# A feed-forward part on 1024-token tiles with streamed weight blocks, 512-column products, a one-instruction gelu and joined down sums

## What was changed

A tile has 1024 tokens, and there are four. The pairs of tile and weight block are walked in 11 visits: a visit keeps one tile's seven matrices in SBUF for several blocks, whose weights are loaded one half block at a time into two slots. A unit is half a block of one tile, so there are 128. Its seven products are 512 columns wide, the down sums of the two units of a block are joined in one PSUM group of six matmuls, and every block's down sums are added to the tile's rows. Gelu is one ScalarE instruction on each half; the product with up is one VectorE instruction on each half. Blocks 3 to 15 are unpacked one unit (eight VectorE operations) per feed-forward unit, in the first 78 units. The core of the diff:

```diff
-TILE = 512
+TILE = 1024
...
-    NQ = TILE // P
-    GB = 2
-    NG = NCP // GB
-    NS = 2 * GB
+    NE = TILE // TOK
     NM = 7
+    AHEAD_MATS = 4
...
+            h_ahead = [sb("h_ahead0", [P, AHEAD_MATS, 2, 2, HALF], F32R)]
+            h_once = sb("h_once", [P, NM - AHEAD_MATS, 2, 2, HALF], F32R)
+            h_ahead.append(sb("h_ahead1", [P, AHEAD_MATS, 2, 2, HALF], F32R))
+            d_slot = [sb(f"d_slot{j}", [P, 2, 2, D], F32R) for j in range(2)]
...
-            gate_val = sb("gate_val", [P, 2, 2, HALF], F32)
-            up_val = sb("up_val", [P, 2, HALF], F32)
-            gate_sq = sb("gate_sq", [P, 2, HALF], F32)
-            inter = sb("inter", [P, 2, HALF], F32)
-            inter_parts = sb("inter_parts", [P, 2, 2, TILE], F32R)
-            d_slot = [sb(f"d_slot{j}", [P, 2, 2, 256], F32R) for j in range(NS)]
-            h_in = [first_tile, sb("h_in1", [P, NM, 2, 2, HALF], F32R)]
-            acc = [sb(f"acc{k}", [P, 2, 2, D], F32) for k in range(2)]
...
+            gate = sb("gate", [P, 2, HALF], F32)
+            up = sb("up", [P, 2, HALF], F32)
+            inter_parts = sb("inter_parts", [P, 2, 2, 2, HALF], F32R)
+            acc = sb("acc", [P, 2, NE, D], F32)
+            down = [ps(f"down{i}", [P, D], F32) for i in range(4)]
+            bank_a = [ps(f"bank_a{i}", [P, HALF], F32) for i in range(2)]
+            bank_b = ps("bank_b", [P, HALF], F32)
+            bank_c = ps("bank_c", [P, HALF], F32)
...
-        H_B11, H_B21, H_B22, H_T1, H_T2, H_T3, H_T4, H_B12 = range(NM + 1)
+        H_B11, H_B21, H_T2, H_T3, H_T1, H_B22, H_T4, H_B12 = range(NM + 1)
+
+
+        VISITS = [(0, range(0, 3)), (1, range(0, 3)), (2, range(0, 3)), (3, range(0, 7)), (2, range(3, 7)), (1, range(3, 7)),
+                  (0, range(3, 13)), (1, range(7, 16)), (2, range(7, 16)), (3, range(7, 16)), (0, range(13, 16))]
+        STEPS = [(v, block) for v, (_, blocks) in enumerate(VISITS) for block in blocks]
+        NV, NB2 = len(VISITS), len(STEPS)
+        assert sorted((VISITS[v][0], block) for v, block in STEPS) == [(s, block) for s in range(NF) for block in range(NCP)]
+        FIRST = [m == 0 or STEPS[m - 1][0] != STEPS[m][0] for m in range(NB2)]
+        LAST = [m == NB2 - 1 or STEPS[m + 1][0] != STEPS[m][0] for m in range(NB2)]
+        NU = 2 * NB2
+        FIRST_HALF, SECOND_HALF = 0, 1
+
+        def mat(v, h):
+            return h_ahead[v % 2][:, h] if h < AHEAD_MATS else h_once[:, h - AHEAD_MATS]
...
+            def load_gate_up(n):
+                block = STEPS[n // 2][1]
+                sp.dma_start(gu_slot[n % 2][:].bitcast(F32), w_scr[block, n % 2]).then_inc(gu_ld[n % 2], 16)
+
+            def load_down(m):
+                sp.dma_start(d_slot[m % 2][:].bitcast(F32), d_scr[STEPS[m][1]].rearrange("p n v k h -> p n v (k h)")).then_inc(d_ld[m % 2], 16)
+
+            def load_mat(v, h):
+                sp.dma_start(mat(v, h).bitcast(F32), h_scr[VISITS[v][0], :, h]).then_inc(h_ld[h], 16)
+
+            def load_acc(v, q):
+                sp.dma_start(acc[:, q], out_tiles[VISITS[v][0], :, q]).then_inc(acc_ld[q], 16)
+
+            def store_acc(v, q):
+                sp.dma_start(out_tiles[VISITS[v][0], :, q], acc[:, q]).then_inc(acc_stored[q], 16)
...
+            def turn_acc(m, q):
+
+                v = STEPS[m][0]
+                sp.wait_ge(acc_added, 8 * m + (4 if q == SECOND_HALF else 8))
                 passed()
...
+                store_acc(v, q)
+                if v + 1 < NV:
+                    sp.wait_ge(acc_stored[q], (v + 1) * 16)
+                    passed()
+                    load_acc(v + 1, q)
+
+            blocks_loaded = 1
+            for n in range(1, NU):
+                m, j = divmod(n, 2)
+                v = STEPS[m][0]
+
+                sp.wait_ge(p4_full, n)
                 passed()
...
+                if n + 1 < NU:
+                    if STEPS[(n + 1) // 2][1] >= blocks_loaded:
+                        blocks_loaded += 1
+                        weights_stored(blocks_loaded)
+                    load_gate_up(n + 1)
+                if j == 0:
+                    if m >= 2:
+                        sp.wait_ge(down_full, 8 * (m - 1))
+                        passed()
+                    load_down(m)
+                    if m >= 2 and LAST[m - 2]:
+                        turn_acc(m - 2, FIRST_HALF)
+                elif m >= 1 and LAST[m - 1]:
+                    turn_acc(m - 1, SECOND_HALF)
+
+                since = n - 2 * next(k for k in range(NB2) if STEPS[k][0] == v)
+                if v + 1 < NV and 1 <= since <= AHEAD_MATS:
+                    load_mat(v + 1, since - 1)
+                if j == 1 and LAST[m] and v + 1 < NV:
+                    for h, full in ((H_T1, p5_full), (H_B22, p3_full), (H_T4, p4_full)):
+                        sp.wait_ge(full, n + 1)
+                        passed()
+                        load_mat(v + 1, h)
...
-                for n, (lhsT, rhs) in enumerate(pairs):
-                    ins = pe.matmul(bank[:, 0:HALF], lhsT, rhs, start=(start and n == 0), stop=(n == len(pairs) - 1), skip_group_check=True)
...
+            def product(n, bank, w, h, start=True):
+                v = STEPS[n // 2][0]
+                if n % 2 == 0 and FIRST[n // 2]:
+                    pe.wait_ge(h_ld[h], (v + 1) * 16)
+                for c in range(2):
+                    for i, (u, part) in enumerate(THREE):
+                        ins = pe.matmul(bank[:], gu_slot[n % 2][:, w, u, c * P:(c + 1) * P], mat(v, h)[:, c, part, :],
+                                        start=(start and c == 0 and i == 0), stop=(c == 1 and i == 2), skip_group_check=True)
                 return ins
...
+            def down_chunk(m, k):
+
+                q, e = (SECOND_HALF, k) if k < NE else (FIRST_HALF, k - NE)
+                turn = 8 * m + k
+                if k == 0:
+                    pe.wait_ge(d_ld[m % 2], (m // 2 + 1) * 16)
+                if k % NE == 0:
+                    pe.wait_ge(inter_ready[q], 2 * m + 2)
+                if turn >= 4:
+                    pe.wait_ge(acc_added, turn - 3)
+                bank = down[turn % 4]
+                for j in range(2):
+                    for i, (u, part) in enumerate(THREE):
+                        ins = pe.matmul(bank[:], inter_parts[:, j, u, q, e * P:(e + 1) * P], d_slot[m % 2][:, j, part, :],
+                                        start=(j == 0 and i == 0), stop=(j == 1 and i == 2))
+                ins.then_inc(down_full, 1)
...
+            def ffn_unit(n):
+
+                m, j = divmod(n, 2)
+                a = bank_a[n % 2]
+
+                def down_of_last_block(k):
+                    if m >= 1:
+                        down_chunk(m - 1, NE * j + k)
+
+                pe.wait_ge(gu_ld[n % 2], (n // 2 + 1) * 16)
+                if n >= 2:
+                    pe.wait_ge(gelu_done[SECOND_HALF], n - 1)
+                product(n, a, W_A11, H_B11).then_inc(p1_full, 1)
+                if n >= 1:
+                    pe.wait_ge(gate_added[FIRST_HALF], n)
+                product(n, bank_c, W_A12, H_B21).then_inc(p2_full, 1)
                 pe.wait_ge(p1_copied, n + 1)
-                product(bank_a[j % 2], j, par, W_S2, H_T2, start=False).then_inc(p6_full, 1)
-                if j >= 1 or not first:
-                    pe.wait_ge(up_first, n)
-                product(bank_b, j, par, W_S3, H_T3).then_inc(p7_full, 1)
-                if do_down:
-                    down_piece(behind, jd, 1, first_down)
+                product(n, a, W_S2, H_T2, start=False).then_inc(p6_full, 1)
+                down_of_last_block(0)
+                if n >= 1:
+                    pe.wait_ge(up_added[FIRST_HALF], n)
+                product(n, bank_b, W_S3, H_T3).then_inc(p7_full, 1)
+                down_of_last_block(1)
                 pe.wait_ge(p6_copied, n + 1)
-                product(bank_a[j % 2], j, par, W_S1, H_T1, start=False).then_inc(p5_full, 1)
-                if do_down:
-                    down_piece(behind, jd, 2, first_down)
-                    down_piece(behind, jd, 3, first_down)
+                product(n, a, W_S1, H_T1, start=False).then_inc(p5_full, 1)
+                down_of_last_block(2)
+                down_of_last_block(3)
                 pe.wait_ge(p5_copied, n + 1)
-                product(bank_a[j % 2], j, par, W_S4, H_B22, start=False).then_inc(p3_full, 1)
-                pe.wait_ge(up_second, n + 1)
-                product(bank_b, j, par, W_A22, H_T4, start=False).then_inc(p4_full, 1)
-
-            def ffn_tile(g, pair, par):
-                for j in range(NS):
-                    ffn_step(g, pair, par, j)
-
-            NPAIR = NF // 2
-            for j in range(NS):
-                if j == 2:
-                    for name in ("h2", "h3"):
-                        evacuated(pe, BEHIND, name)
-                ffn_step(0, 0, 0, j, first=True)
-            ffn_tile(0, 0, 1)
-            with pe.Fori(1, NPAIR) as p:
```

(284 more changed lines are left out.)

168 lines of the change are left out of this document (11 added, 157 removed).

## The computation

```python
def dequant_nvfp4(W_packed, scales, block=32):
    low, high = W_packed & 15, W_packed >> 4 & 15
    vals = NVFP4_LUT[jnp.stack([low, high], axis=-1).reshape(N, -1)]
    return (vals.reshape(N, K // block, block) * scales[:, :, None]).reshape(N, K)

xt = x.reshape(4096, 512)                       # after the adapted 512x512 projection
Wg, Wu = dequant(gate), dequant(up)             # [4096, 512]
Wd = dequant(down)                              # [512, 4096]
gate = jnp.einsum('th,nh->tn', xt, Wg)
up = jnp.einsum('th,nh->tn', xt, Wu)
gelu = jnp.tanh(0.7978845608028654 * (gate + 0.044715 * gate ** 3)) * gate * 0.5 + gate * 0.5
out = x + jnp.einsum('tn,hn->th', gelu * up, Wd)
```

## Baseline

| what | value |
|---|---|
| median of 3 runs | 2799.06 us |
| span of the profiled execution | 2793.0 us |
| PE, DVE, ACT, POOL busy share of the span | 95%, 78%, 44%, 36% |
| chain that ended last: PE, DVE, issue, ACT | 78%, 15%, 4%, 2% |
| gate and up matmuls, 128x256 (L881, banks a, b and c) | x6144, x3072, x1536 |
| down matmuls, 128x512 (L889) | x3072 |
| DVE low part, 128x512 from two operands (L1434) | x256, 796 ns each |
| ACT copy of the high part, 128x512 (L1132) | x256, 633 ns each |
| DMA, mean rate over the span | 215 GB/s |

### Its profile

The page is one execution under the profiler, slowest core; times in us unless marked ns, Lnnn a source line. Parts: engine busy times, 40 slices in busy tenths (PEclk is TensorE's granted clock), DMA queues, the critical chain, the costliest instruction groups (busy, mean ns, idle before and its releaser), DMA issues.

```text
span 2793.0 us, 54312 instructions
## 1 busy us (share of the span) xinstructions
PE 2661.9 (95%) x19200; PEld 2441.9 (87%) x19200; DVE 2176.9 (78%) x3724; ACT 1226.9 (44%) x2425; POOL 993.3 (36%) x1189
## 2 busy tenths in 40 slices
PE   5899989999799999999999999999999999999998
PEld 4787878888699999999999999999999999999998
DVE  6877787877578888888888888888888888755555
ACT  4444545445344444444444444444444444444443
POOL 3454444534324343433434353433344343200000
PEclk9999999999999999999999999999999999999999
DMA  3223223232776697678667766966786586657452
GB/s 117 90 87 102 88 99 98 87 104 76 283 270 237 221 360 264 222 267 318 243 242 297 275 242 235 365 235 225 264 340 239 211 338 256 248 199 288 182 202 76
DMA packets 197576, 599.87 MB, mean 215 GB/s; under 512 B 21224, under 2 KB 80488, under 8 KB 185200
## 3 DMA queue, kind: packets, MB, share of 16 engines
q1 hardware_dynamic: 162160, 496.89, 48.7%
q0 software_dynamic: 35328, 101.82, 9.8%
HBM read 417.83 MB, written 180.75 MB: 214 GB/s over the span
## 4 chain that ended last, share of the span: by engine, by line
PE 78%; DVE 15%; issue 4%; ACT 2%; POOL 0%; SPq 0%; DMA 0%; DVEq 0%; ACTq 0%; POOLq 0%
PE bank_a L881 22%; PE down L889 22%; PE bank_b L881 12%; PE proj L711 11%; PE bank_c L881 6%; DVE inter L1427 2%; DVE inter L1418 1%; PE scores L751 1%; DVE lut_line L1215 1%; PE pv L776 1%; PE scores L760 1%; DVE inter_parts L1434 1%; ACT inter L1128 1%; DVE probs L1308 1%; DVE hs L1242 1%
## 5 line engine op out<-in xcount | busy, mean ns | idle before, releaser
L881 PEld LDWEIGHTS bank_a<-h_in,gu_slot 128*128 128x128 f32 x6144 | 855.1, 190 | 70.7 <-ACT copy_p L1164 5.7
L881 PE MATMUL bank_a<-h_in,gu_slot 128*128 128x256 f32 x6144 | 898.2, 282 | 2.8 <-ACT copy_p L1164 2.8
L889 PE MATMUL down<-d_slot,inter_parts 128*128 128x512 f32 x3072 | 837.4, 394 | 2.0 <-DVE inter_parts L1434 2.0
L889 PEld LDWEIGHTS down<-d_slot,inter_parts 128*128 128x128 f32 x3072 | 529.0, 190 | 69.1 <-DVE inter_parts L1434 2.4
L881 PE MATMUL bank_b<-h_in,gu_slot 128*128 128x256 f32 x3072 | 456.5, 284 | 20.0 <-DVE up_val L1440 20.0
L592 POOL TENSOR_TENSOR lut_v<-lut_v,signed_scale 128x512 f32<-128x512 f32 x96 | 124.1, 1292 | 880.0 <-DVE lut_v L1231 880.0
L881 PEld LDWEIGHTS bank_b<-h_in,gu_slot 128*128 128x128 f32 x3072 | 404.4, 192 | 27.8 <-DVE up_val L1440 27.8
L1166 ACT ACTIVATE gate_val<-bank_a 128x256 f32<-128x256 f32 x256 | 98.1, 383 | 428.7 <-PE bank_a L881 428.7
L1414 DVE TENSOR_TENSOR up_val<-bank_b,copy_p 128x256 f32<-128x256 f32 x256 | 108.2, 423 | 206.0 <-PE bank_b L881 206.0
L1434 DVE TENSOR_TENSOR inter_parts<-inter,inter_parts 128x512 fp32r<-128x512 f32 x256 | 203.7, 796 | 33.7 <-ACT inter_parts L1132 33.7
L881 PE MATMUL bank_c<-h_in,gu_slot 128*128 128x256 f32 x1536 | 226.6, 284 | 0.0
(11 more groups left out here) (123 smaller groups left out, 3677.4 us busy)
## 6 DMA issues: line engine op xcount, KB each, us to landing
h_in<-h_scratch SPq DMA_DIRECT2D x64, 3584.0 KB, 12.9
acc<-out SPq DMA_DIRECT2D x64, 1024.0 KB, 5.4
out<-acc SPq DMA_DIRECT2D x64, 1024.0 KB, 4.3
gu_slot<-w_scratch SPq DMA_DIRECT2D x32, 1792.0 KB, 10.3
w_scratch<-w_parts POOLq DMA_DIRECT2D x96, 512.0 KB, 6.7
h_scratch<-h_out SPq DMA_DIRECT2D x32, 896.0 KB, 5.0
d_scratch<-w_parts POOLq DMA_DIRECT2D x32, 512.0 KB, 3.2
d_slot<-d_scratch SPq DMA_DIRECT2D x32, 512.0 KB, 16.9
```

The lines of the kernel that those rows point to most:

```text
L881: ins = pe.matmul(bank[:, 0:HALF], lhsT, rhs, start=(start and n == 0), stop=(n == len(pairs) - 1), skip_group_check=True)
L889: ins = pe.matmul(down[tc][:].rearrange("p (k h) -> p k h", k=2), inter_parts[:, j % 2, u, tc * P:(tc + 1) * P], d_slot[j][:, :, v, :], st ...
```

## Forecast, written ahead of the run

TensorE was taken to bound the feed-forward part: 2799 us, less 78 us for cheaper wide matmuls, plus 49 us of waits (39 for GpSimd, 10 for tile changes and start), gives 2770 us, range 2725 to 2825.

## On the chip

The kernel needs nearly the same time, 0.49% less.

The changed kernel takes 2784.97 us (median of 4 runs) against 2798.46 us: a ratio of 0.9951, interval 0.9937 to 0.9965, or 13.5 us less. 29 us were forecast (2799 to 2770 us).

What follows compares the result with a forecast made beforehand.

Steps and rivals of the forecast that it cites:

- The cost of a unit: Feed-forward part on TensorE: 42 + 24 matmuls of 512 columns at 0.231 us, 15.25 us a unit, 1952 us for 128.
- The wait for GpSimd: VectorE waits twice a block for GpSimd's gate-and-up unit; 26 waits at 1.5 us of TensorE waiting, 39 us.
- Start and changes of tile: Ten changes of tile and the later start of the feed-forward part were put at 10 us together.
- The strongest way to be slower: GpSimd's 19.2 us holds VectorE, and TensorE with it, 5 us at 26 waits: 130 us, near 2861 us; slower had 0.20.
- the 49 us that the prediction gave them: Waits added to the forecast: 39 us for VectorE's waits for GpSimd, 10 us for tile changes and later start.
- the 2030 us reckoned: Feed-forward part before the change: 256 steps, each 7.94 us early and 7.98 us late, about 2030 us.
- Two readings: From the profile before: a 512-column matmul at 0.232 us, and a late feed-forward step at 7.98 us.
- Gelu off the path: Shorter gelu on ScalarE in the feed-forward part is off the path and counts nothing.

## Review

### Why the prediction was wrong: the wait was found, and priced at less than half

The main cause of the small gain: 512-column products save TensorE 79 us, and 70 us of them go back into waits, nearly all because VectorE now waits for GpSimd's unpacking ahead of work that TensorE needs. In the spans (2793.0 and 2784.1 us) the feed-forward part took 2040 us before, 256 steps of 7.79 us (1994 us) and 46 us of waits. After it takes 2031 us: 128 units of 14.96 us (1915 us) and 116 us of waits, 88 of them from 800 to 2000 us (22 before), 19 ahead of that, 8 behind it.

- **The cost of a unit** was taken as 66 matmuls at 0.231 us, 15.25 us. They took 0.2267 us, 14.96 us, 37 us less over 128 units. The down matmul's 0.232 us of before belonged to its place beside 256-column products: with the products cut in halves six took 1.38 to 1.39 us again, with all of them wide 1.36 us. Cut products made a unit 15.59 us, so that 128 took as long as the 256 steps before, and the kernel 42 us slower: the width carries this gain.
- **The wait for GpSimd was the step that failed, by its size.** The prediction had VectorE wait twice in each of 13 blocks and priced each wait at 1.5 us of TensorE's time, 39 us. There were 24 such waits between 800 and 2000 us, and TensorE lost 88 us there: 56 us idle and some 32 us in slower matmuls, most of it by the clock. VectorE waited 3.4 us each time on average (82.7 us in all), and TensorE stood idle for 2.3 us of it. The chain behind the wait (product with up, high part, copy of the first product) was longer than usual too: in 23 of the 24 cases the product with up took 1.84 to 1.88 us in place of 0.68, beside a pass of GpSimd's that the end of the wait had released. That is up to 27 us of the idle time (an estimate, 1.17 us for each); no run tells the wait's own part from that of the slower product. The clock had no term in the sum: after a wait of 2.4 us the granted clock stood at 0.50 and then 0.77 for some 4 us, and 12 of the 23 waits of TensorE were followed by such a stretch. The Trainium skill, page "TensorE: Matmul & The Clock Gate", section "HAM oscillation — how this bites in real kernels", tells of a kernel that waits for data in every round of its loop and starts every round at the slow clock. This trace agrees for about half of the waits: after the other 11, of 1.0 to 2.1 us, matmuls went on at full clock, and the mean from 800 to 2000 us is 0.98, against 1.00 where nothing waits.
- **That the loss comes with the unpacking** is shown by leaving the unpacking of these blocks out: 2694 us, no time lost from 800 to 2000 us. That it is the wait, and not VectorE's load, is shown by leaving all work in: with one more buffer for unpacked values, so that VectorE need not wait, and loads no longer queued behind stores, the kernel took 2692 us with VectorE busy for 976 of 1200 us (927 in the changed kernel). The same came of only moving the waiting operation behind the gelu chain, with the same mending of the queue (2692 us), where VectorE went on waiting 49.6 us.
- **Behind this wait stood another, which the prediction had not seen.** With the buffer alone the kernel took 2742 us: between 800 and 2000 us TensorE now waited 18.6 us for weights, since the sync queue waits for a store of the sums to land before it asks for the next weights. In the changed kernel these weights cost 2 us there, because the stops for GpSimd gave them time. Storing the sums in quarters and loading the next ones a unit later gave nothing clear of noise alone (1 us), and 43 us beside the buffer; with the third half block's weights loaded early as well it was 50 us.
- **Start and changes of tile** were put at 10 us. The start alone lost 19 us, 9.8 us of it a wait for the third half block's weights, issued behind the queue's wait for the stored hidden rows and the loads of the sums.
- **The strongest way to be slower**, 5 us for each of 26 waits and 2861 us in all, had the right mechanism; 88 us over 24 waits is 3.7 us each, nearer to it than to the 1.5 us taken.
- **That it came out faster at all was luck of the sum.** Waits cost 67 us more than the 49 us that the prediction gave them. What made up for it is a unit 37 us cheaper in all, and a feed-forward part that took 2040 us before, not the 2030 us reckoned: 29 + 37 + 10 - 67 = 9 us, the difference of the spans. At the price taken for a unit the kernel would have been slower than before.
- **Two readings were off**, too little to matter: three down matmuls in 0.69 us are 0.230 us each and not 0.232, and 2642 matmuls in 390 us make a step of 7.97 us and not 7.98.
- **Gelu off the path** was right in that nothing was gained: alone, in the kernel before, it made the kernel not faster but 11 us slower, and why stays open.

### What to carry to other kernels

When a change speeds up the engine that bounds a stage, list the waits that its helpers have on each other, and ask of each what stands behind it in program order: a wait costs the bounding engine its own length beyond the slack, and after it a stretch at the slow clock in about half of the cases here. A wait that goes away uncovers the next one, so mend them together before judging either: here two edits of the load queue that gave nothing clear of noise alone (1 and 4 us) were worth 50 us beside a third. And no load whose slot is free should stand in a queue behind a wait for a store.

### What the runs showed of the hardware

After TensorE had stood for 2.4 us its granted clock was 0.50, the lower level of 1.2 GHz, and it was back at 1.00 some 5 us after the restart; 12 of the 23 waits of TensorE between 800 and 2000 us had such a sequel, the other 11, of 1.0 to 2.1 us, had none; in all this came to some 32 us beside 56 us of idle time.

VectorE passes with two operands in SBUF slow down beside GpSimd, those with one in PSUM do not. In the changed kernel the low part took 1220 ns while unpacking ran and 704 ns later, the addition of a down sum from PSUM 686 and 692 ns:

```profile
L1404 DVE TENSOR_TENSOR acc<-down,acc 128x512 f32<-128x512 f32 x298 | 204.4, 686 | 115.9 <-PE down L883 100.0 <-DMA acc<-out 15.1
L1393 DVE TENSOR_TENSOR inter_parts<-up,inter_parts 128x512 fp32r<-128x512 f32 x148 | 180.6, 1220 | 0.0
...
L1404 DVE TENSOR_TENSOR acc<-down,acc 128x512 f32<-128x512 f32 x181 | 125.2, 692 | 195.3 <-PE down L883 190.9 <-DMA acc<-out 4.5
L1393 DVE TENSOR_TENSOR inter_parts<-up,inter_parts 128x512 fp32r<-128x512 f32 x92 | 64.8, 704 | 0.7
```

(Groups by line and shape from 800 to 2000 us, and from 2000 to 2680 us: count, busy us, mean ns, idle before.) The Trainium skill, page "GPSIMD Engine Reference", section "1. Specifications", says that GpSimd shares its SBUF interfaces with VectorE and that instructions with two SBUF inputs are among those that contend; these rows agree.

A 512-column matmul cost 0.2317 us beside 256-column ones (six in 1.39 us) and 0.2267 us among its like (six in 1.36 us).
